# Heads paired in 32 rows, band keys left out, and late steps reordered in a conv, attention and experts kernel

### Which function is being tuned?

```python
x = x + proj(softmax(q k^T) v)            # conv attention, one head, after a group norm
x = x + fire(group_norm_like(x))          # squeeze 1x1, expand 1x1 and 3x3
# tokens: [4, 256, 128]
x = x + band_attention(ln(x))             # 8 heads of 16, query i sees keys i-63 .. i
x = x + quantized_ffn(ln(x))              # binarized weight, output rounded to 1/7
x = x + causal_attention(ln(x))           # 8 heads of 16, query i sees keys 0 .. i
h = ln(x)
gates = softmax(top2(h @ W_router))
for e in range(8):
    x += gates[:, e] * (relu(h @ W1[e] + b1[e]) @ W2[e] + b2[e])   # 128 -> 512 -> 128
```

### What was edited?

- Heads r and r + 4 share 32 output rows of the mix. Head r's values stand in the first 16 of 32 columns with zeros behind, those of head r + 4 behind 16 zeros, and both accumulate into the same PSUM region. The inverse sums, their turned form, the normalized result and the output weights have half the columns.
- In the band layer, units of queries 128 to 255 have no keys 0 to 63 in scores, maximum and exponential. The probabilities there are zeroed once by GpSimd, and units of queries 0 to 127 get a buffer of their own.
- VectorE makes its four masked keys by two products of two heads each, the first one ahead of the queries' low part. The first units wait for their pair of masked keys alone.
- GpSimd splits one expert in each of the second and third phases and two in the last phase, instead of two, two and none.
- In the experts, TensorE's turns of the last tokens and of the routes come after the block's second product, and ScalarE's copies of them one block later.

```diff
+BAND_FROM = 64
-        vh = each("vh", [128, TT, HEADS, HP])
+        vh = each("vh", [128, TT, 2 * (HG * HP + HD)])
+        early_prob = each("early_prob", [128, 512], n=2, scope=attention_memory)
-        rb = each("rb", [128, TT, HEADS, HP], n=2, scope=attention_memory)
-        rT = each("rT", [128, 512], n=2, scope=attention_memory)
-        attnT = each("attnT", [128, HG, 128], n=2, scope=attention_memory)
+        rb = each("rb", [128, TT, HEADS, HD], n=2, scope=attention_memory)
+        rT = each("rT", [128, T], n=2, scope=attention_memory)
+        attnT = each("attnT", [128, TT, 128], n=2, scope=attention_memory)
+        def prob_of(n, u):
+            if unit_query(u) == 0:
+                return early_prob[n % 2]
+            return prob[n][:, sum(unit_query(v) for v in range(u)) % 2, :]
+        def unit_keys(a, u):
+            return slice(BAND_FROM if (a, unit_query(u)) == (0, 1) else 0, unit_width(u))
+        def row(h):
+            return HP * (h % HG) + HD * (h // HG)
+        def opening_unit(n, r):
+            return next(u for u in range(UNITS) if r in [h % HG for h in unit_heads(n, u)])
+        def value_rows(n, kt, h):
+            g, r = divmod(h, HG)
+            return vh[n][:, kt, g * HG * HP + r * HP:g * HG * HP + (r + 1) * HP]
...
+            def zero_unseen(n):
+                pool.wait_ge(pT0_full, n + 1)
+                G.memset(prob[n][:, 0:2, :].rearrange("q b (h k) -> q (b h) k", k=T)[:, :, 0:BAND_FROM], 0.0
+                         ).then_inc(unseen_zeroed[n], 1)
             for n in range(B):
+                zero_unseen(n)
+            for n in range(B):
                 power(0, n)
...
                 if p == len(PHASES) - 1:
+                    split_weights(E - 2)
                     for n in before:
                         power(3, n)
                     for n in before:
                         lower_tokens(n)
+                    split_weights(E - 1)
                 else:
-                    split_weights(E // 2 + 2 * p - 2)
                     for n in before:
                         power(1, n)
-                    split_weights(E // 2 + 2 * p - 1)
+                    split_weights(E // 2 + p - 1)
...
-                copy(rT[n % 2][:, :], lane[n][2][:, :]).then_inc(rT_ready, 1)
+                copy(rT[n % 2][:, :], lane[n][2][:, 0:T]).then_inc(rT_ready, 1)
...
-                if blk == LAST_NORM:
+                if blk == LAST_NORM + 1:
                     for n in PAIRS[1]:
                         turned(3, n)
-                if blk == LAST_ROUTES:
+                if blk == LAST_ROUTES + 1:
                     turn_routes(1)
...
-                    pe.wait_ge((kM_ready, kM_act_ready)[n % 2], (a * B + n) // 2 + 1)
+                if u in (0, 1):
+                    pe.wait_ge((kM_ready, kM_act_ready)[n % 2], 2 * ((a * B + n) // 2) + u + 1)
...
                 for part in (q_hi, q_lo):
-                    mm(dst[:, :], part[n % 2][:, g, i * 128:(i + 1) * 128],
-                       kM[n % 2][:, heads[0]:heads[-1] + 1, 0:width],
+                    mm(dst[:, :, keys], part[n % 2][:, g, i * 128:(i + 1) * 128],
+                       kM[n % 2][:, heads[0]:heads[-1] + 1, keys],
                        start=(part is q_hi), stop=False, skip_group_check=True)
-                seen = slice(128, T) if (a, i) == (1, 1) else slice(0, width)
+                seen = slice(128, T) if (a, i) == (1, 1) else keys
...
-                    last = mm(lane[n][3][HP * r:HP * r + HP, col:col + 128], vh[n][:, kt, h, :],
-                              probT[n][:, u % 2, at:at + 128],
-                              start=(kt == 0), stop=(kt == key_tiles - 1), tile_position=(0, HP * r))
+                    last = mm(lane[n][3][HP * r:HP * r + HP, col:col + 128], value_rows(n, kt, h),
+                              probT[n][:, u % 2, at:at + 128], start=(u == opening_unit(n, r) and kt == 0),
+                              stop=(u, kt) == (UNITS - 1, key_tiles - 1), tile_position=(0, HP * r), skip_group_check=True)
...
-                for g in range(2):
-                    for i in range(TT):
-                        col = (2 * g + i) * 128
-                        last = nc.tensor.transpose(
-                            lane[n][2][:, col:col + 128],
-                            rb[n % 2][:, i, HG * g:HG * g + HG, :].rearrange("q h d -> q (h d)"), ident)
+                for i in range(TT):
+                    last = nc.tensor.transpose(lane[n][2][:, i * 128:(i + 1) * 128],
+                                               rb[n % 2][:, i, :, :].rearrange("q h d -> q (h d)"), ident)
...
-                    for g in range(2):
-                        last = mm(lane[n][2][:, i * 128:(i + 1) * 128], attnT[n % 2][:, 2 * g + i, :],
-                                  A_WO[a][:, g * 128:(g + 1) * 128], start=(g == 0), stop=(g == 1))
+                    last = mm(lane[n][2][:, i * 128:(i + 1) * 128], attnT[n % 2][:, i, :], A_WO[a],
+                              start=True, stop=True)
...
+                if blk == LAST_NORM + 1:
+                    for n in PAIRS[1]:
+                        product(3, n)
+                down(blk)
                 if blk == LAST_NORM:
                     for n in PAIRS[1]:
                         turn(3, n)
-                if blk == LAST_NORM + 1:
-                    for n in PAIRS[1]:
-                        product(3, n)
                 if blk == LAST_ROUTES:
                     turn_routes(1)
-                down(blk)
...
-                for h in range(HG):
-                    last = V.tensor_scalar(kM[n % 2][:, h, :], k_parts[n % 2][:, 0, :].bitcast(F32),
-                                           const("headmask", h, h + 1), None, ALU.mult)
-                last.then_inc(kM_ready, 1)
+                first = unit_heads(n, 2 * pair)[0]
+                heads = slice(first, first + 2)
+                shape = [128, 2, T]
+                V.tensor_tensor(kM[n % 2][:, heads, :],
+                                k_parts[n % 2][:, 0:1, :].bitcast(F32).to_broadcast(shape),
+                                const("headmask")[:, heads].unsqueeze(2).to_broadcast(shape), ALU.mult
+                                ).then_inc(kM_ready, 1)
...
-                V.tensor_tensor(attnT[n % 2][:, :, :], lane[n][3][:, :].rearrange("d (n q) -> d n q", n=HG),
-                                rT[n % 2][:, :].rearrange("d (n q) -> d n q", n=HG), ALU.mult).then_inc(attn_ready, 1)
+                V.tensor_tensor(attnT[n % 2][:, :, :], lane[n][3][:, 0:T].rearrange("d (n q) -> d n q", n=TT),
+                                rT[n % 2][:, :].rearrange("d (n q) -> d n q", n=TT), ALU.mult).then_inc(attn_ready, 1)
...
                 lower_keys(a, ns[0])
+                masked_keys(a, ns[0], 0)
                 lower_queries(a, ns[0])
                 lower_keys(a, ns[1])
-                masked_keys(a, ns[0])
+                masked_keys(a, ns[0], 1)
                 lower_queries(a, ns[1])
```

More of the change, by code:

```diff
@@ L36 @@
     group=128, vecs=8, wq=128, wk=128, wv=128, ident=128, wp=128, squeeze=96, conv=3 * 128,
-    aq=256, ak=256, av=128, ao=256, ident_bf=64, band0=64, band1=128, fw=128, fb=256, mean=128,
-    cq=256, ck=256, cv=128, co=256, causal0=64, causal1=128, headmask=8, router=8,
+    aq=256, ak=256, av=128, ao=128, ident_bf=64, band0=64, band1=128, fw=128, fb=256, mean=128,
+    cq=256, ck=256, cv=128, co=128, causal0=64, causal1=128, headmask=8, router=8,
     iota=8, b1=E * HC, b2=E,
@@ L214, in build @@
             sem(n) for n in ("av_full", "rb_ready", "rT_full", "rT_ready", "attn_ready", "wo_full", "t_ready"))
+        unseen_zeroed = sems("unseen_zeroed")
         s_full, max_ready, exp_done, pT_full, pT_ready = (
@@ L341, in _ @@
                 G.memset(spad[n][:, :, :], 0.0).then_inc(pool_pre, 1)
-                G.memset(vh[n][:, :, :, :], 0.0).then_inc(pool_pre, 1)
+                G.memset(vh[n][:, :, :], 0.0).then_inc(pool_pre, 1)
             pool.wait_ge(pool_pre, 1 + 2 * B)
@@ L471, in masked_keys @@
                 act.wait_ge(k_parts_ready, a * B + n + 1)
-                for h in range(HG):
-                    last = copy(kM[n % 2][:, h, :], k_parts[n % 2][:, 0, :].bitcast(F32), const("headmask", h, h + 1))
-                last.then_inc(kM_act_ready, 1)
+                for pair in range(2):
+                    for h in unit_heads(n, 2 * pair):
+                        last = copy(kM[n % 2][:, h, :], k_parts[n % 2][:, 0, :].bitcast(F32),
+                                    const("headmask", h, h + 1))
+                    last.then_inc(kM_act_ready, 1)
             def exps(a, n, u):
@@ L480, in exps @@
                     act.wait_ge(pT_full[n], a * UNITS + u - 1)
-                width = unit_width(u)
+                if a == 0 and u < 3 and unit_query(u) == 1:
+                    act.wait_ge(unseen_zeroed[n], 1)
+                width, keys = unit_width(u), unit_keys(a, u)
                 for i, h in enumerate(unit_heads(n, u)):
```

(54 more changed lines are left out.)

### What does the profiler show before the change?

The page is one execution under the profiler, slowest core; times in us unless marked ns, Lnnn a source line. Parts: engine busy times, 40 slices in busy tenths (PEclk is TensorE's granted clock), DMA queues, the critical chain, the costliest instruction groups (busy, mean ns, idle before and its releaser), DMA issues.

```text
span 256.0 us, 4620 instructions
## 1 busy us (share of the span) xinstructions
PE 239.6 (94%) x1539; PEld 178.9 (70%) x1541; DVE 205.2 (80%) x532; ACT 175.1 (68%) x500; POOL 83.6 (33%) x151
## 2 busy tenths in 40 slices
PE   7999997899998989989898998998999999999994
PEld 2688666566865657656576676786788788888882
DVE  3587789967697798978889575879599799599985
ACT  2385356699679977798678986951965395677650
POOL 5200226988898646685351200002200000000000
PEclk9999999999999999999999999999999999999999
DMA  7900000022223200000000000510111001521101
GB/s 209 345 19 3 0 1 0 0 85 83 85 82 87 82 3 0 0 3 1 3 0 1 3 3 3 164 45 0 41 44 40 3 0 44 189 60 41 42 0 41
DMA packets 9318, 11.84 MB, mean 46 GB/s; under 512 B 704, under 2 KB 5952, under 8 KB 9168
## 3 DMA queue, kind: packets, MB, share of 16 engines
q1 hardware_dynamic: 8864, 11.23, 14.1%
q10 hardware_dynamic: 432, 0.33, 0.4%
HBM read 11.00 MB, written 0.56 MB: 45 GB/s over the span
## 4 chain that ended last, share of the span: by engine, by line
PE 56%; DVE 28%; ACT 10%; issue 4%; DMA 1%; POOL 1%; DVEq 0%; SPq 0%; ACTq 0%
DVE negmax L1102 6%; ACT prob L483 5%; PE bank L726 5%; PE bank L674 5%; PE bank L702 4%; PE bank L978 4%; PE bank L979 4%; PE bank L981 4%; PE bank L966 4%; PE bank L967 4%; PE bank L968 4%; PE bank L742 3%; DVE hlo L1356 2%; DVE kM L1090 2%; PE bank L792 2%
## 5 line engine op out<-in xcount | busy, mean ns | idle before, releaser
L483 ACT ACTIVATE prob<-bank,negmax 128x256 f32<-128x256 f32 (+1 forms) x128 | 52.6, 434 | 8.5 <-DVE negmax L1102 8.3
L615 ACT ACTIVATE hb<-bank,pk 128x512 f32<-128x512 f32 x64 | 42.7, 708 | 17.8 <-PE bank L968 17.8
L1356 DVE TENSOR_TENSOR hlo<-hb,hhi 128x512 fp32r<-128x512 f32 x64 | 42.7, 689 | 12.2 <-ACT hhi L618 11.1
L1102 DVE TENSOR_REDUCE negmax<-bank 128x2 f32<-128x512 f32 (+1 forms) x48 | 32.6, 685 | 12.4 <-PE bank L708 12.3
L726 PE MATMUL bank<-pk,prob 128*128 128x128 f32 x192 | 29.5, 278 | 6.0 <-ACT prob L483 3.2
L726 PEld LDWEIGHTS bank<-pk,prob 128*128 128x128 f32 x192 | 21.8, 142 | 10.9 <-ACT prob L483 5.8
L483 ACT ACTIVATION_READ_ACCUMULATOR prob<-bank,negmax 128x1 f32 x128 | 28.1, 219 | 0.0
L348 POOL TENSOR_TENSOR rstd<-ve,neghalf 128x2 f32<-128x2 f32 x16 | 11.5, 728 | 49.0 <-DVE ve L1063 49.0
L450 ACT ACTIVATE probT<-bank 128x512 f32<-128x512 f32 x38 | 22.8, 613 | 4.6 <-PE bank L726 3.3
L966 PE MATMUL bank<-xhi,w_hi 128*128 128x512 f32 x64 | 25.4, 397 | 0.2
L978 PE MATMUL bank<-hhi,w_hi 128*128 128x512 f32 x64 | 25.3, 395 | 0.0
(11 more groups left out here) (149 smaller groups left out, 485.8 us busy)
## 6 DMA issues: line engine op xcount, KB each, us to landing
w_raw<-w SPq DMA_DIRECT2D x16, 256.0 KB, 3.2
comb_b<-routes SPq DMA_DIRECT2D x16, 256.0 KB, 3.3
pk<-packed SPq DMA_DIRECT2D x1, 1408.0 KB, 9.0
pk<-packed SPq DMA_DIRECT2D x1, 560.0 KB, 6.0
xs<-x SPq DMA_DIRECT2D x3, 128.0 KB, 2.7
out<-acc SPq DMA_DIRECT2D x3, 128.0 KB, 1.7
xs<-x ACTq DMA_DIRECT2D x1, 128.0 KB, 2.9
out<-acc ACTq DMA_DIRECT2D x1, 128.0 KB, 1.7
```

Of the source, the lines that this page charges most:

```text
L483: last = nc.scalar.activation(prob[n][:, u % 2, i * width:(i + 1) * width], lane[n][u % 2][:, i * width:(i + 1) * width], ACT.Exp, bias=ne ...
L615: nc.scalar.activation(hb[blk % 2][:, j, :], h_bank[j][:, :], ACT.Relu, bias=bias).then_inc(h_ready, 1)
L1102: V.tensor_reduce(negmax[n][:, unit_query(u), heads[0]:heads[-1] + 1], lane[n][u % 2][:, :].rearrange("q (h k) -> q h k", h=len(heads)), A ...
L1356: V.tensor_tensor(hlo[blk % 2][:, j, :], hb[blk % 2][:, j, :], hhi[blk % 2][:, j, :].bitcast(F32), ALU.subtract).then_inc(hlo_ready, 1)
```

### How fast was the old version?

| what | value |
|---|---|
| median time | 257.71 us (257.69 to 257.94) |
| profiled execution | 257.78 us, span 256.0 us |
| PE (TensorE matmul) busy | 239.6 us, 94% |
| DVE (VectorE) busy | 205.2 us, 80% |
| ACT (ScalarE) busy | 175.1 us, 68% |
| POOL (GpSimd) busy | 83.6 us, 33% |
| granted TensorE clock | 1.0 of full speed throughout |

### What was expected?

TensorE was taken to set the pace mostly, VectorE at phase starts. TensorE's 8.4 us, phase starts' 2 us and late turns' at most 1 us made 11 us at best; counting 8 us gave 249.6 us, between 246.3 and 253.2.

### What happened to the run time?

The edit saved 3.4% of the run time.

The changed kernel takes 249.01 us (248.68 to 249.13), against 257.7 us on the same chip. The ratio is 0.9657, with a 95% interval of 0.9645 to 0.9669, so 8.7 us are gone.

What follows compares the result with a forecast made beforehand.

Steps and rivals of the forecast that it cites:

- Halved inverse sums and projection take 5.6 us off TensorE: Two heads in 32 rows halve turned inverse sums and output projection: about 1.4 us per image pair, 5.6 us over four.
- The band's shorter scores give 2.8 us: Band layer's later-query units: a quarter fewer score columns saves TensorE 0.17 us per unit, 2.8 us over 16 units.
- The starts of phases give 2 us beyond TensorE's part: Phase starts, where VectorE leads: wider masked keys, halved normalization and earlier first scores yield 0.5 us each, 2 us in all.
- Late turns save at most 1 us: Turns of the last tokens behind a block's second product save the wait ahead of the transposes, at most about 1 us.
- The splits only move: GpSimd's splits of the experts' weights only change place; no gain was counted for them.
- The strongest way to slower: Last phase: norms and TensorE wait for an expert's split and late weights, giving 259 us; chance of slower overall 0.04.
- Three quarters of 11 us: Whole kernel: 11 us at best, of which three quarters, 8 us, were counted on because three engines are close to balance.
- TensorE's two terms: Halved inverse sums and projection (5.6 us) and the band layer's shorter scores (2.8 us), together 8.4 us.

### Why was the prediction right, and which of its steps were not?

The prediction gave 249.6 us and the kernel takes 249.0 us. The total and the direction were right. That the total came so close is partly luck: of its terms some were off by half, one was missing, and the errors cancelled.

**Main cause.** The 8.7 us come from work and waits taken off the limiting engine in three kinds of place (the starts of the phases, the band layer's units, and the experts), and they get through because GpSimd's splits were moved out of the way. Undone one at a time in the changed kernel, the pairing is worth 4.5 us, the masked keys 2.25 us, the late turns in the experts 2.1 us, the band's left-out keys 1.5 us, and the order of the splits 5.2 us. The last is not a gain of its own: put alone into the kernel before, it costs 0.4 us. With all the other parts and the old order the kernel takes 254.3 us, so only 3.4 us of the gain would have come. The first four alone come to 10.35 us, more than 8.7 us. The moved splits cost 0.46 us of the difference. In the second and third phases the parts overlap: there the single losses add up to 1.93 and 1.56 us, where the whole change gained 1.51 and 1.17 us. The rest was not separated.

- *Halved inverse sums and projection take 5.6 us off TensorE.* The sizes were right (1.78 to 0.89 us for the projection of a pair, 1.02 to 0.44 us for its turns), the share that is felt was not. With TensorE's instructions put back alone the kernel lost 2.7 us: 1.3 us in the experts, where TensorE has no gaps, but only 0.4 us at each of three earlier phase starts, since the projection there is done while the chain of waits runs over VectorE and ScalarE.
- *The band's shorter scores give 2.8 us.* The matmuls shrank as foreseen, by 0.12 us per two score matmuls. With all keys back the kernel lost 1.5 us (1.8 us counted from the start of the band layer). At the start of the band layer ScalarE's exponentials took over the chain, and in the second phase VectorE is the limit.
- *The starts of phases give 2 us beyond TensorE's part.* The mechanism was right, the size half of what was measured: 2.25 us for the masked keys and 1.8 us for the pairing's shorter copies and normalization (4.5 less 2.7 us). VectorE works there without a pause from the masked keys to the first maximum.
- *Late turns save at most 1 us.* They saved 2.1 us. The prediction priced one wait, TensorE's for the norm of the last tokens. With the early turns put back TensorE stands 0.79 us for it, which costs 0.95 us. ScalarE's six copies then come ahead of the hidden layer, and TensorE loses another 0.27 us. And the turn of the routes, for which the prediction had no term, makes TensorE wait for VectorE as well: 0.52 us.
- *The splits only move.* This step failed: the prediction gave the new order no share in the gain. In the kernel before, a split ended just as the variance came that the next power needs (the power waited 0.17 us), so it had no slack. With the old order put back into the changed kernel, VectorE waited 4.16 us and TensorE 3.89 us, TensorE's granted clock fell to 0.50 (1.2 GHz) meanwhile and stayed there for its first 3 us of work, and the kernel lost 5.2 us.
- *The strongest way to slower: a split ahead of the last phase's powers delays the norms.* It did not, but only just: in the changed kernel the power there waited 0.17 us for its variance behind the split. The danger stood in the second phase under the old order, and the change had removed it. In the last phase the moved splits cost 0.46 us in another way, by holding an operation of VectorE. The pairing is worth 0.54 us in that stretch, and this is why it gained only 0.08 us in all.
- *Three quarters of 11 us.* For TensorE's two terms 8.4 us were forecast, and 4.2 us were felt (2.7 and 1.5 us). The discount for three engines close to balance pointed the right way, but it had to be a half for TensorE's terms, while the phase starts and the late turns gave twice what was forecast.

### What carries over to other kernels?

Before shortening a chain, look for producers off the path that are ready just in time: an idle time of 0.17 us behind one is no slack, and it turns into the limit as soon as the rest speeds up. Where three engines are nearly balanced, price a cut by the engine that leads at that point of the program and not by its busy share of the whole: here TensorE's halved turns and projection were felt in full only in the experts, and to a third at the phase starts, where VectorE leads. A wait for another engine in the middle of a saturated stream costs more than its own length, since the engines behind it drain too: 0.79 us became 1.2 us here. And a new form of an operation can slow the engine beside it, so read that engine's operations again after the change.

### What did the runs show of the hardware?

- With the old order of the splits in the changed kernel, TensorE was kept waiting for 3.89 us and came back at a granted clock of 0.50. Pieces of work nearly doubled: the sixteen products of probabilities and values took 1.01 us against 0.57 us. A power that GpSimd gave 4.3 us late so cost 5.7 us of the phase. The Trainium skill, page "TensorE: Matmul & The Clock Gate", section "What's actually happening", puts an idle TensorE at 1.2 GHz; the trace agrees.
- VectorE's subtraction on four elements per partition took 0.61 us beside a GpSimd subtraction of 0.73 us, and 0.17 us without it. These 0.44 us are what the moved splits cost.
- It also goes the other way. While VectorE made its masked keys in wide products of 0.69 us, two of GpSimd's operations took 0.88 and 1.16 us; with the narrow form of the masked keys they took 0.40 and 0.73 us.
